# Another sequence for the projections and the windowed attention of a fused two-layer kernel

### What does this kernel compute?

```python
def _L0_xattn_ref(tgt, memory, tgt_mask, ...):        # tgt (2, 2048, 512), memory (2, 77, 512)
    q = _linear(tgt, q_w, q_b)
    k = _linear(tgt, k_w, k_b)
    v = _linear(tgt, v_w, v_b)
    tgt2 = _linear(_attention(q, k, v, tgt_mask), o_w, o_b)      # 16 heads of 32
    x = _layernorm(tgt + tgt2, ln1_g, ln1_b)
    q = _linear(x, cq_w, cq_b)
    k = _linear(memory, ck_w, ck_b)
    v = _linear(memory, cv_w, cv_b)
    tgt2 = _linear(_attention(q, k, v, None), co_w, co_b)
    x = _layernorm(x + tgt2, ln2_g, ln2_b)
    tgt2 = _linear(jax.nn.relu(_linear(x, lin1_w, lin1_b)), lin2_w, lin2_b)
    return _layernorm(x + tgt2, ln3_g, ln3_b)

def _attention(q, k, v, mask):
    ...
    scores = jnp.einsum('bqhd,bkhd->bhqk', qh, kh) / jnp.sqrt(jnp.float32(hd)).astype(q.dtype)
    scores = jnp.where(mask[None, None] != 0, jnp.finfo(scores.dtype).min, scores)
    p = jax.nn.softmax(scores, axis=-1)
    return jnp.einsum('bhqk,bkhd->bqhd', p, vh).reshape(B, Lq, D)
```

### What does the change do?

- x, q and k weights come in two pieces of 512 KB instead of four of 256 KB, the window's x and the k weights ahead of the small constants; the stacks of groups 0 and 1 are all issued ahead of the cv weights.
- VectorE makes the low halves of the q and v weights; GpSimd made them before and now writes the ones rows of the stacks at once.
- TensorE runs 10 steps of the v projection ahead of the first near pair, 14 instead of 12 near pairs stand ahead of the first slot, and the maxima of group 0 are transposed after the third step of the context values, with 5 near pairs and one context step behind them.
- In the slots, the two first tiles of a group are weighed together at its slot 11, and its last tile and both sums together at slot 3 of the next group. The maxima of a next group are transposed at slot 3 (before: 7), turn stands at 7 (5), spread at 10 (9), and ScalarE's other work moves with them.
- At the end the sum of the last tile stands ahead of its weighing, and divide, rounding and low half run in two halves of 256 columns.
- Mask blocks are loaded and looked at in another order, the bias, gain and shift rows of the first layer norm come ahead of the last mask block, and GpSimd adds the bias to the residual ahead of the low half of group 2.

Left out below are the sizes of semaphore lists and the two waits that count one more low half.

```diff
@@ -54,7 +54,7 @@
 PAIRS = JH * KC * T // 2
-EARLY = 12
+EARLY = 14
 ROWS, BIASED_ROWS = 99, 97
@@ -92,6 +92,12 @@
+    def read_twice(self, name):
+        bank = self.at[name][1]
+        self.fills[bank] += 1
+        self.last[bank] = bank, self.fills[bank]
     def pair(self, name):
@@ -148,17 +154,15 @@
         if name in self.pieces:
-            eng.wait_ge(self.pieces[name][c], 16)
+            if c % 2 == 0:
+                eng.wait_ge(self.pieces[name][c // 2], 16)
         elif c == 0:
...
         u = self.index[name]
-        if u >= 2 and c == 0:
-            s = self.units[u - 2][1]
-            sp.wait_ge(self.split[s % 2], self.split_value(s, 3))
-        sp.dma_start(self.raw[u % 2][:, c, :], self.units[u][0][:, c * BANK:(c + 1) * BANK]).then_inc(
-            self.pieces[name][c], 16)
+        sp.dma_start(self.raw[u % 2][:, c:c + 2, :].rearrange("p c n -> p (c n)"),
+                     self.units[u][0][:, c * BANK:(c + 2) * BANK]).then_inc(self.pieces[name][c // 2], 16)
@@ -254,50 +258,47 @@
-    early = iter(range(EARLY))
     for t in range(WT):
...
             yield "value", (t, c)
-            if t > 0:
-                yield "near", next(early)
+            if t == WT - 1 and c > 0:
+                yield "near", c - 1
     for o in range(KC):
         yield "key", o
-        if o < 4:
-            yield "near", next(early)
-    yield "rows", 0
+        yield "near", 3 + o
     for c in range(KC):
         yield "context_value", c
+        if c == 2:
+            yield "rows", 0
+        yield "near", 7 + c
+    for n in range(11, EARLY):
+        yield "near", n
     for s in range(SLOTS):
...
             yield "near", pair
-        if r == 7 and j == 0:
-            yield "rows", 1
+        if r == 3 and j < JH - 1:
+            yield "rows", j + 1
         if j > 0:
-            if r == 0:
+            if r == 3:
+                yield "weigh", (j - 1, 2)
                 yield "sum", (j - 1, 0)
-            if r == 2:
-                yield "weigh", (j - 1, 2)
-            if r == 3:
                 yield "sum", (j - 1, 1)
-            if r == 5:
+            if r == 7:
                 yield "turn", j - 1
-            if r == 7 and j < JH - 1:
-                yield "rows", j + 1
-            if r == 9:
+            if r == 10:
                 yield "spread", j - 1
-        if r == 6:
+        if r == 11:
             yield "weigh", (j, 0)
-        if r == 10:
             yield "weigh", (j, 1)
-        if s == SLOTS - 3:
+        if s == SLOTS - 4:
             yield "verdict", 0
...
     yield "sum", (JH - 1, 1)
+    yield "sum", (JH - 1, 2)
     yield "weigh", (JH - 1, 2)
-    yield "sum", (JH - 1, 2)
     yield "turn", JH - 1
@@ -362,7 +363,7 @@
         self.k, self.setup = k, setup
-        self.mask = [k.at(f"mask{b}", kb, [P, T, KEYS], I32) for b, kb in enumerate((120, 132, 140, 24))]
+        self.mask = [k.at(f"mask{b}", kb, [P, T, KEYS], I32) for b, kb in enumerate((120, 132, 140, 132))]
         self.first = k.at("first_row", 128, [P, WIN], I32)
...
@@ -719,7 +722,7 @@
             elif what == "rows":
-                banks.plan([f"m{n}"], [7])
+                banks.plan([f"m{n}"], [2])
             elif what == "score":
@@ -730,6 +733,8 @@
                 banks.plan([f"i{n}"], [7])
+                if n == JH - 1:
+                    banks.read_twice(f"i{n}")
             elif what == "verdict":
@@ -871,8 +876,14 @@
                 act.wait_ge(self.proj.stacks_in[i], self.proj.STACKED)
-        act.wait_ge(banks.read_of(f"i{j}"), banks.drained(f"i{j}"))
-        act.activation(self.out[0][:, j, :], self.quotient[:, :], ACT.Copy).then_inc(self.hi_done, 1)
+        if j < JH - 1:
+            act.wait_ge(banks.read_of(f"i{j}"), banks.drained(f"i{j}"))
+            act.activation(self.out[0][:, j, :], self.quotient[:, :], ACT.Copy).then_inc(self.hi_done, 1)
+            return
+        for half in range(2):
+            cols = slice(half * SHARE // 2, (half + 1) * SHARE // 2)
+            act.wait_ge(banks.read_of(f"i{j}"), banks.drained(f"i{j}") + half)
+            act.activation(self.out[0][:, j, cols], self.quotient[:, cols], ACT.Copy).then_inc(self.hi_done, 1)
@@ -904,8 +915,22 @@
             dve.wait_ge(self.split, j)
-        dve.tensor_tensor(self.quotient[:, :], self.av[:, :], banks.bank(f"i{j}"), ALU.mult).then_inc(
-            banks.read_of(f"i{j}"), 1)
+        if j < JH - 1:
+            dve.tensor_tensor(self.quotient[:, :], self.av[:, :], banks.bank(f"i{j}"), ALU.mult).then_inc(
+                banks.read_of(f"i{j}"), 1)
+            return
+        for half in range(2):
+            cols = slice(half * SHARE // 2, (half + 1) * SHARE // 2)
+            dve.tensor_tensor(self.quotient[:, cols], self.av[:, cols], banks.bank(f"i{j}")[:, cols],
+                              ALU.mult).then_inc(banks.read_of(f"i{j}"), 1)
+    def lo_last(self, dve):
+        j = JH - 1
+        for half in range(2):
+            cols = slice(half * SHARE // 2, (half + 1) * SHARE // 2)
+            dve.wait_ge(self.hi_done, j + 1 + half)
+            dve.tensor_tensor(self.out[1][:, j, cols], self.quotient[:, cols], self.out[0][:, j, cols].bitcast(F32),
+                              ALU.subtract).then_inc(self.split, 1)
...
@@ -1651,49 +1676,48 @@
             def _(sp):
-                for c in range(KC):
+                for c in (0, 2):
                     proj.sync_x(sp, c)
                     ring.load_piece(sp, "q", c)
+                proj.sync_wx(sp)
+                for c in (0, 2):
+                    ring.load_piece(sp, "k", c)
                 setup.sync(sp)
                 choice.sync_row(sp)
-                proj.sync_wx(sp)
-                for c in range(KC):
-                    ring.load_piece(sp, "k", c)
+                proj.sync_v_row(sp)
                 ring.load(sp, "v")
-                proj.sync_v_row(sp)
                 c0.sync(sp, "ck")
...
                     proj.sync_q(sp, j)
+                proj.evicted(sp, "k")
+                for j in range(2):
+                    proj.sync_k(sp, j)
                     proj.sync_bias(sp, j)
-                proj.evicted(sp, "k")
-                proj.sync_k(sp, 0)
                 c0.sync(sp, "cv")
                 sp.dma_start(c0.row[:, :], a["cv_b"].partition_broadcast(CTX)).then_inc(c0.row_in, 16)
-                proj.sync_k(sp, 1)
                 for j in range(2, JH):
                     proj.sync_q(sp, j)
+                    proj.sync_k(sp, j)
                     proj.sync_bias(sp, j)
-                    proj.sync_k(sp, j)
                 ring.load(sp, "o")
...
                     sp.wait_ge(proj.stacks_in[j], proj.STACKED)
+                sp.wait_ge(ready, banks.made("s0"))
                 choice.sync_mask(sp, 0)
-                sp.wait_ge(ready, banks.made("c0_k0"))
                 choice.sync_first(sp)
                 choice.sync_mask(sp, 1)
-                sp.wait_ge(ready, banks.made("c0_v0"))
                 choice.sync_mask(sp, 2)
...
                 sp.wait_ge(ready, banks.made(f"s{2 * WT * KC - 1}"))
+                tail1.sync_rows(sp)
+                sp.wait_ge(choice.seen, 2)
                 choice.sync_mask(sp, 3)
...
                 ring.load(sp, "k1_1")
-                sp.wait_ge(choice.seen, NB + 3)
-                tail1.sync_rows(sp)
@@ -1716,90 +1740,87 @@
                     att.exp(act, s)
-                    if s < 16 and s % 4 == 2:
-                        ring.round(act, "o", (s // 4,))
-                    if 18 <= s < 34 and s % 4 == 2:
-                        ring.round(act, "cq", ((s - 18) // 4,))
-                    if r == 8 and j < JH - 1:
+                    if j == 0 and r % 3 == 1:
+                        ring.round(act, "o", (r // 3,))
+                    if j == 1 and r % 3 == 1:
+                        ring.round(act, "cq", (r // 3,))
+                    if r == 4 and j < JH - 1:
                         att.scalar_rows(act, j + 1)
-                    if r == 9 and j < JH - 1:
+                    if r == 6 and j < JH - 1:
                         att.scalar_send(act, j + 1)
-                    if j > 0:
-                        if r == 3:
-                            att.scalar_av(act, j - 1)
-                        if r == 4:
-                            att.scalar_sums(act, j - 1)
-                        if r == 11:
-                            att.scalar_hi(act, j - 1)
+                    if j > 0 and r == 5:
+                        att.scalar_sums(act, j - 1)
+                        att.scalar_av(act, j - 1)
+                    if j > 1 and r == 1:
+                        att.scalar_hi(act, j - 2)
+                att.scalar_hi(act, JH - 2)
+                att.scalar_sums(act, JH - 1)
                 att.scalar_av(act, JH - 1)
-                att.scalar_sums(act, JH - 1)
                 att.scalar_hi(act, JH - 1)
...
                     proj.vector_x(dve, c)
+                    ring.rest(dve, "q", (c,))
```

(63 more changed lines are left out.)

### What does the profiler show before the change?

One profiled execution on the slowest core, in us unless ns is written; L12 is line 12 of the kernel. 1 busy time (PEld: TensorE's weight loads), 2 busy tenths in 40 slices (PEclk: granted clock), 3 DMA queues, 4 the chain that ended last, 5 costly groups with the idle time before them and its releaser, 6 DMA issues.

```text
span 412.0 us, 5721 instructions; the slowest of 8 cores (405.1 to 412.0 us)
## 1 busy us (share of the span) xinstructions
PE 351.2 (85%) x2074; PEld 266.5 (65%) x2074; DVE 216.8 (53%) x370; ACT 175.2 (43%) x503; POOL 185.3 (45%) x178
## 2 busy tenths in 40 slices
PE   3994976889883577998799999989997799999993
PEld 2782854344231457986675988868885698877872
DVE  0750754365942177488665564532237733574455
ACT  2850004467561112496720766732221437565510
POOL 1893003465536535358513899820003633573212
PEclk9998797899898699999989999999999999999997
DMA  7979999605043300485003163052223030000001
GB/s 156 312 198 224 231 244 329 224 3 196 13 122 58 82 1 2 125 284 157 24 2 132 44 184 138 21 173 77 75 85 103 0 103 0 2 2 1 27 25 51
DMA packets 10677, 43.57 MB, mean 106 GB/s; under 512 B 1641, under 2 KB 2042, under 8 KB 6932
## 3 DMA queue, kind: packets, MB, share of 16 engines
q1 hardware_dynamic: 10388, 43.09, 35.6%
q10 hardware_dynamic: 256, 0.07, 0.1%
HBM read 36.51 MB, written 1.05 MB: 91 GB/s over the span
## 4 chain that ended last, share of the span: by engine, by line
PE 50%; DVE 9%; POOL 3%; issue 2%; ACT 1%; POOLq 0%; DVEq 0%; ACTq 0%
PE psum L122 14%; PE psum L124 13%; PE psum L123 13%; PE psum L1347 3%; PE psum L1366 3%; POOL var_eps L1135 2%; DVE stats L1119 2%; PE psum L647 2%; PE psum L662 2%; DVE stream L1117 2%; DVE stream L1130 1%; POOL rstd L1138 1%; PE psum L1331 1%; PE psum L1146 1%; DVE x_t_lo L1158 1%
## 5 line engine op out<-in xcount | busy, mean ns | idle before, releaser
L199 POOL TENSOR_TENSOR weights_lo<-weights_raw,weights_hi 128x512 fp32r<-128x512 f32 x40 | 53.5, 1350 | 68.6 <-ACT weights_hi L191 55.1
L122 PE MATMUL psum<-x_t_hi,weights_lo 128*128 128x256 f32 (+1 forms) x176 | 56.6, 322 | 0.0
L199 DVE TENSOR_TENSOR weights_lo<-weights_raw,weights_hi 128x512 fp32r<-128x512 f32 x32 | 30.9, 1026 | 46.0 <-ACT weights_hi L191 46.0
L124 PE MATMUL psum<-x_t_hi,weights_hi 128*128 128x256 f32 (+1 forms) x176 | 54.9, 312 | 0.0
L123 PE MATMUL psum<-x_t_lo,weights_hi 128*128 128x256 f32 (+1 forms) x176 | 54.8, 311 | 0.0
L1135 POOL TENSOR_SCALAR var_eps<-mean_var 128x1 f32<-128x1 f32 x16 | 12.6, 787 | 88.3 <-DVE mean_var L1121 88.3
L191 ACT ACTIVATE weights_hi<-weights_raw 128x512 fp32r<-128x512 f32 x56 | 31.6, 623 | 32.9 <-PE psum L124 29.8
L881 DVE TENSOR_REDUCE minus_most<-psum 128x2 f32<-128x768 f32 x32 | 30.2, 954 | 27.7 <-PE psum L754 27.5
L827 ACT ACTIVATE weights<-psum 128x512 f32<-128x512 f32 x48 | 28.2, 596 | 29.3 <-PE psum L769 28.0
L123 PEld LDWEIGHTS psum<-x_t_lo,weights_hi 128*128 128x128 f32 x176 | 33.3, 189 | 2.1
L122 PEld LDWEIGHTS psum<-x_t_hi,weights_lo 128*128 128x128 f32 x176 | 33.1, 188 | 2.3
(11 more groups left out here) (165 smaller groups left out, 849.6 us busy)
## 6 DMA issues: line engine op xcount, KB each, us to landing
weights_raw<-in_weights SPq DMA_DIRECT2D x18, 1024.0 KB, 5.6
mask<-in_mask_blocks SPq DMA_DIRECT2D x4, 1024.0 KB, 10.6
weights_raw<-in_weights SPq DMA_DIRECT2D x8, 256.0 KB, 8.3
q_stack<-query_chunks_hi SPq DMA_DIRECT2D x8, 256.0 KB
v_raw<-in_weights SPq DMA_DIRECT2D x2, 1024.0 KB, 12.0
k_stack<-key_chunks_hi SPq DMA_DIRECT2D x8, 192.0 KB
own_x_t<-in_x_t SPq DMA_DIRECT2D x4, 256.0 KB, 8.4
ck_raw<-in_weights SPq DMA_DIRECT2D x1, 1024.0 KB, 14.6
```

The source lines that it names most:

```text
L122: pe.matmul(out, w[1], x[0], start=first, stop=False)
L124: return pe.matmul(out, w[0], x[0], start=False, stop=last)
L199: eng.tensor_tensor(self.halves[s % 2][1][:, c, :], self.raw[u % 2][:, c, :], self.halves[s % 2][0][:, c, :].bitcast(F32), ALU.subtract).t ...
```

### What were the times without the change?

| what | value |
|---|---|
| time, median of 3 runs | 412.86 us |
| profiled execution | 413.76 us |
| span of its slowest core | 412.0 us (the others from 405.1) |
| TensorE, VectorE, GpSimd, ScalarE busy | 351.2, 216.8, 185.3, 175.2 us |
| idle time of ScalarE ahead of the exponentials, most of it waiting for scores | 29.3 us |
| TensorE busy, granted clock and DMA share in 0 to 20 us | 12.61 us, 1.00, 0.86 |
| the same in 20 to 40 us | 14.31 us, 0.98, 0.88 |
| in 40 to 60 us | 17.95 us, 0.85, 1.03 |
| in 60 to 80 us | 14.38 us, 0.83, 0.82 |
| in 80 to 100 us | 18.90 us, 0.91, 0.26 |
| in 100 to 120 us | 16.29 us, 0.91, 0.21 |
| in 120 to 140 us | 8.97 us, 0.78, 0.35 |
| in 200 to 412 us | 195.90 us, 0.98, 0.18 |

### What was predicted before the run?

Up to the branch at 138 us, TensorE was taken as paced by waits and the lower clock following them; behind it nothing changes. Gains of 7.5 + 4 + 1.3 + 1.1 = 13.9 us gave 399 us, range 392 to 407 us.

### Did it help?

The kernel now needs 1.4% more time.

The changed kernel took 418.6 us, the median of four runs (417.21 to 419.92), against 412.83 us before (410.84 to 414.54, four runs): 1.0141 times as long, with a 95% interval of 1.0079 to 1.0203. It is slower, by 0.8% to 2.0%.
The slowest of eight cores is a rough measure here, so two others stand beside it. The mean span over all cores was 409.1 us in the profiled execution before (the mean of the eight spans), and 412.4 us as the mean of the four runs after.

| moment, us, median of 8 cores | before | changed |
|---|---|---|
| first matmul | 7.6 | 9.7 |
| first matmul of the k projection | 21.4 | 22.6 |
| first near pair | 40.5 | 38.1 |
| maxima of group 0 transposed | 57.0 | 51.7 |
| first score | 64.8 | 59.8 |

What follows compares the result with a forecast made beforehand.

Steps and rivals of the forecast that it cites:

- the term for the slots: First to last score, 57 us before: removed waits and less slow clock, minus starved ScalarE, give 4 us in all.
- The waits that the prediction hoped to lose: In the slots: second wait for maxima (1.7 us) and three of four for the evicted sums (about 2.4 us) go.
- strongest way to the other side: Full DMA queues bring stacks no sooner, first pieces 3 us later; starving blocks outweigh removed waits: 417 us; slower by over 1%: 0.04.
- 7.5 us were expected: Ahead of first score: about 3.5 and 1.5 us of waits back, 4 us more, minus 1.5 us for later first pieces.
- the 4 us expected of moved near pairs and a better clock: Ahead of the first score: two near pairs move and the slow clock around the gaps shrinks, 4 us.
- 2.4 us were expected: Behind the last score: 1.3 us from the earlier sum and halves, and 1.1 us from GpSimd's earlier bias additions.
- the 1.3 forecast: Behind the last score: the sum ahead of the weighing and the halves save about 1.3 us.
- the forecast gain: At the block's end: GpSimd's bias additions, 1.1 us behind VectorE's last low half, are done earlier, 1.1 us.

### Why was the prediction wrong?

The prediction was 399 us from four terms: 7.5 us gained ahead of the first score of the windowed attention, 4 us in its 48 slots (from first to last score), 1.3 us behind the last score, and 1.1 us where GpSimd ends the attention's block. The kernel became 1.4% slower, at 418.6 us; a loss of over 1% had been given a chance of 0.04.

**The main cause is one instruction of ScalarE in the wrong place.** The change transposes the maxima of the next group at slot 3, just ahead of a block of 24 matmuls, but lets ScalarE round them only behind the exponential of slot 4, whose score TensorE makes behind that block. The maxima stood in PSUM for 4.2 us. VectorE waited up to 4.5 us in a group for them (10.9 us in three groups on the slowest core). In the first two groups TensorE's next near pair, to whose PSUM bank the change had also moved the maxima, waited 1.8 us each time. In the third group three mask looks of 2.2 us each came so late that the inverse sums kept TensorE 4.0 us. With the rounding alone moved ahead of that exponential, first to last score fell from 63.1 to 55.1 us, TensorE's idle time in it from 11.9 to 6.9 us (6.2 before the change; medians of the cores), and the mean over the cores' spans from 412.4 to 406.2 us. Three other variants timed beside it, all with the rounding still late, had means of 411.3 to 412.6 us. Timed again, the kernel with the earlier rounding took 0.9957 times the kernel before (0.9879 to 1.0035), where the change as made took 1.0141 times. Whether the maxima in a bank of their own would have helped as well, no run tells.

**The step that failed was the term for the slots**: "blocks of 24 matmuls starve ScalarE for some 2 us a group, so I count 4 us in all." It measured a loss of 7.5 us (first to last score, 55.6 us before and 63.1 after, medians of the cores). The starving was seen, the wrong thing was hung on it. ScalarE did wait 3.2 us behind a block, but the prediction priced this as idle time of ScalarE, and did not ask which instruction of ScalarE stood behind the starved one and who needed it. As idle time it cost nothing: with the rounding moved and the blocks kept, ScalarE still waited 2.88 us behind a block, but its idle time ahead of the exponentials of slots 1 to 47 was 19.8 us in all, against 20.3 before the change and 27.4 with it. The waits that the prediction hoped to lose did go or shrink: those for the evicted sums (3.2 us before) are gone from TensorE's waits.

The prediction's strongest way to the other side, 417 us by a late k stack, late first pieces and starved blocks, came near the time by luck. The first pieces were 2.1 us late (3 by that way), but the first near pair, which needs the stack, came 2.4 us sooner, and the starving was not what cost. Putting weighing and sums back at their former places made the slots no shorter: 66.3 us, and 57.9 to 62.6 us with the rounding mended, against 54.3 to 57.7 with the blocks kept and the rounding mended. ScalarE's copies kept their new places in both, and TensorE waited 3.1 us for them, so the price of the blocks by themselves stays open.

**Even mended, the slots give nothing.** They took 55.1 and 56.0 us in two executions against 55.6 before (medians), not 4 us less. The first group took 15.1 and 16.1 us against 13.5 before. TensorE's idle time is nearly that of before (6.9 and 6.4 against 6.2 us), but the granted clock in the slots was 0.84 and 0.83 against 0.91, and in the 12 us behind the first score 0.50 against 0.73. Why it is lower there stays open: in the 8 us ahead of the first score TensorE was busy for 3.5 us in both mended executions and for 3.6 before. The last group gained 2 us (9.9 against 11.9) but left 48 instead of 32 matmuls of weighing and sums behind the last score.

**Ahead of the first score, 7.5 us were expected and 5.0 came** (4.8 in the mean over the cores, by which the parts below add up). Up to the k projection the kernel was 2.1 us later, where the larger first pieces had been forecast to cost 1.5. From there to the first near pair it took 3.5 us less, as forecast: the wait for the k stack (4.9 us) went. From there to the transposed maxima it took 4.1 us less, about the 4 us expected of moved near pairs and a better clock. The part that failed is the last one: from the transposed maxima to the first score it took 0.7 us more, where the shorter wait for them had been forecast to give 1.5. Near pairs put behind the maxima did shorten TensorE's wait (4.4 to 2.7 us in the median, though only 3.9 to 3.8 from slowest core to slowest core), but the first score starts when the DMA of the maxima's low half has landed, and that took 7.3 instead of 6.8 us (medians). The DMA engines were 101% and 106% busy from 56 to 60 and from 60 to 64 us on core 5. On the slowest core the start was 5.9 us later than on the slowest before, and the first score only 1.0 us earlier. With the first pieces in quarters the first matmul came 2.1 us sooner, but the first score 0.8 us later.

**Behind the last score, 2.4 us were expected and about 0.5 came.** From the last score to the first matmul behind the branch it was 15.2 us before and 14.7 after (medians; 15.8 and 14.7 in the mean). The halves and the earlier sum save 1.1 us of the 1.3 forecast (from the last turn to VectorE's last low half 3.9 instead of 5.0 us), but the weighing of two tiles, at slot 11 of the last group too, now lies behind the last score, and the last turn comes 5.7 us after it instead of 4.9. GpSimd had ended the block last on three of the eight cores, 1.1 us behind VectorE on the slowest (133.03 against 131.92 us) and 2.3 and 3.6 us on two others. There the forecast gain came, and on the five others there was none to have.

**Behind the branch the prediction expected no change**, and that held only roughly, 272.8 us before and 273.6 after in the median of the cores. On the slowest core the unchanged code took 2.4 us longer than on the slowest core before (276.2 against 273.8 us), with TensorE at its lower clock for 12.5 us of it against 6.7. These 2.4 us are part of the 5.9 us by which the slowest span grew, and the rounding isn't shown to be their cause: four cores of the mended kernel had such a stretch too.

### What carries over to other kernels?

When a block of work is gathered on one engine, list for every other engine the first instruction that waits for something behind the block, and then what stands behind that instruction in the same program: whatever doesn't need the block belongs ahead of it. A short instruction that frees a bank and feeds two engines (here 0.25 us of rounding) is placed by who waits for it, not by its own length. Sum the gains of a reordering only up to the next shared resource: a first matmul 2.1 us earlier was swallowed whole by the full DMA queues behind it, and filling TensorE's wait for the maxima didn't make their DMA land sooner.

### What did the runs show of the hardware?

- Two DMAs of 8 KB from ScalarE's queue took 7.9 and 8.4 us to land while the other queue's transfers filled the engines (issued at 55 us on core 5 after; DMA share 1.01 and 1.06 from 56 to 64 us). The next pair, issued at 74 us, took 4.5 and 5.7 us, and the first of each of the last two pairs, issued at 89 and 105 us, 1.8 us. The Trainium skill, in "DMA: Bandwidth & Descriptors", section "Queues, rings and completion order", says that an engine takes turns between the queues that have work, a packet at a time. By that rule a small transfer on a queue of its own need not wait for all that the full one holds; the landing times here show that it was still held up, for some 6 us more than in the later pairs, and no run here tells whether by these turns or by something else.
- The clock can stay low for long behind a wait. In the 4 us from 60 to 64 us on core 5 after, TensorE was busy for 0.22 us and the granted clock was 0.75; it was then 0.50 from 64 to 72 and 0.54 from 72 to 76 us. In between TensorE was idle again (1.28 us busy from 68 to 72), so how much of this the first wait alone costs isn't shown.
- The start differs between cores: the first matmul came at 6.6 to 8.2 us before, at 8.5 to 12.8 us with pieces of 512 KB, and at 6.0 to 8.6 us with 256 KB again.
